# Squares of q as one ScalarE instruction per batch row, their row sums on VectorE

**Trace summary.** One profiled execution on the slowest core, in us unless ns is written; L12 is line 12 of the kernel. 1 busy time (PEld: TensorE's weight loads), 2 busy tenths in 40 slices (PEclk: granted clock), 3 DMA queues, 4 the chain that ended last, 5 costly groups with the idle time before them and its releaser, 6 DMA issues.

```text
span 788.3 us, 14378 instructions
## 1 busy us (share of the span) xinstructions
PE 680.3 (86%) x4502; PEld 592.3 (75%) x4502; DVE 622.3 (79%) x2067; ACT 445.3 (56%) x1483; POOL 428.1 (54%) x426
## 2 busy tenths in 40 slices
PE   5448999989889989798899998988998989298875
PEld 5347778778778878787697877887987878298875
DVE  3778989898979898989798989887989875445554
ACT  2324584848464858474748584746485767433221
POOL 3255575746565747565657574656475753434222
PEclk9669999999989999999999998999899999689997
DMA  7000000010000000100000000000000300000000
GB/s 268 4 1 28 2 14 16 1 41 0 2 27 2 2 27 1 42 0 2 27 2 4 25 1 2 0 2 0 1 2 2 160 2 2 1 1 14 15 8 21
DMA packets 5100, 15.19 MB, mean 19 GB/s; under 512 B 800, under 2 KB 2848, under 8 KB 4512
## 3 DMA queue, kind: packets, MB, share of 16 engines
q1 hardware_dynamic: 5024, 14.26, 5.4%
HBM read 13.21 MB, written 1.05 MB: 18 GB/s over the span
## 4 chain that ended last, share of the span: by engine, by line
PE 60%; DVE 24%; POOL 6%; issue 5%; ACT 3%; DMA 1%; POOLq 0%; ACTq 0%; SPq 0%; DVEq 0%
PE bank L489 9%; DVE zprod L1073 9%; PE bank L449 8%; PE bank L520 6%; PE bank L477 5%; PE bank L470 5%; DVE zsub L1077 5%; PE bank L716 4%; POOL sub L1402 3%; PE bank L578 3%; PE bank L624 3%; PE bank L585 3%; PE bank L508 2%; PE bank L703 2%; PE bank L498 2%
## 5 line engine op out<-in xcount | busy, mean ns | idle before, releaser
L1047 DVE SCALAR_TENSOR_TENSOR conv<-bank,w_conv,conv 128x256 f32<-128x256 f32 x288 | 130.5, 480 | 8.0 <-ACT conv L763 3.4
L1073 DVE TENSOR_TENSOR zprod<-sub,zsub 128x20 f32<-128x20 f32 (+15 forms) x512 | 111.7, 258 | 26.5 <-POOL sub L1402 26.5
L1425 POOL TENSOR_TENSOR HT<-zsub,cst 128x512 f32<-128x512 f32 x32 | 38.2, 1216 | 149.7 <-DVE zsub L1077 149.7
L489 PEld LDWEIGHTS bank<-HT,W 128*128 128x128 f32 x768 | 91.6, 192 | 10.4 <-issue 5.7
L489 PE MATMUL bank<-HT,W 128*128 128x64 f32 x768 | 91.4, 272 | 1.5 <-DVE W L1062 1.5
L763 ACT ACTIVATE conv<-bank,w_conv 128x256 f32<-128x256 f32 x96 | 45.2, 473 | 80.0 <-PE bank L449 79.8
L449 PE MATMUL bank<-xs_hi,w_hi 128*128 128x264 f32 x192 | 66.1, 344 | 20.5 <-DVE v_tok L1193 15.2
L1077 DVE TENSOR_REDUCE zsub<-zprod 128x4 f32<-128x20 f32 (+15 forms) x512 | 76.5, 188 | 0.0
L1402 POOL TENSOR_TENSOR sub<-coef 128x1024 f32<-128x1024 f32 x32 | 61.8, 1930 | 0.0
L1386 POOL TENSOR_TENSOR DT<-DT,cst 128x512 f32<-128x512 f32 x32 | 48.6, 1536 | 24.1 <-ACT DT L851 24.1
L879 ACT ACTIVATE gated<-gated,rms 128x128 f32<-128x128 f32 x128 | 39.2, 388 | 33.8 <-POOL rms L1392 33.8
(11 more groups left out here) (173 smaller groups left out, 2131.0 us busy)
## 6 DMA issues: line engine op xcount, KB each, us to landing
w_raw<-wqkvT SPq DMA_DIRECT2D x4, 768.0 KB, 4.6
wg_raw<-wgT SPq DMA_DIRECT2D x4, 512.0 KB, 3.9
wo_raw<-owT SPq DMA_DIRECT2D x4, 512.0 KB, 4.1
x_T<-xT SPq DMA_DIRECT2D x1, 1032.0 KB, 5.1
x_res<-xtok SPq DMA_DIRECT2D x2, 512.0 KB, 6.4
ff_all<-wgateT SPq DMA_DIRECT2D x1, 1024.0 KB, 4.7
ff_all<-wupT SPq DMA_DIRECT2D x1, 1024.0 KB, 6.8
ff_all<-wdownT SPq DMA_DIRECT2D x1, 1024.0 KB, 9.7
```

The source lines that it names most:

```text
L489: last = mm(bankH[b][:, h * HALF:(h + 1) * HALF], lhsT=W[:, lv, b, h], rhs=halves(HT[:, b, h:h + 1], lv, 1), start=True, stop=True)
L1047: stt(out=conv[:, m], in0=view[:, :, HALO - i:XW - i], scalar=w_conv[:, bj * TILES + m, TAPS - 1 - i:TAPS - i], in1=conv[:, m], op0=ALU.mu ...
L1073: tt(out=zprod[:, b, :, 0:t + 1], in0=sub[:, b, :, t, 0:t + 1], in1=zsub[:, b, :, 0:t + 1], op=ALU.mult).then_inc(z_prod.sem, 1)
```

**Timings so far.**

| what | value |
|---|---|
| device time, median of 3 | 794.63 us (788.88 to 795.23) |
| profiled execution, its own time | 790.12 us |
| profiled execution, span | 788.3 us |
| PE busy | 680.3 us (86%) |
| DVE busy | 622.3 us (79%) |
| ACT busy | 445.3 us (56%) |
| POOL busy | 428.1 us (54%) |
| chain that ended last | PE 60%, DVE 24%, POOL 6%, issue 5%, ACT 3% |

**Task.**

```python
qkv = _causal_dwconv_silu(x @ qkv_w.T, conv_w)
q, k, v = jnp.split(qkv, [H * DK, H * DK + HKV * DK], axis=-1)
q = q * rsqrt(sum(q * q, axis=-1, keepdims=True) + 1e-6) * DK ** (-0.5)
...
o = scan(step, S0, (q, k, v, alpha, beta))        # S <- a S + k (b (v - k S)),  o = q S
o = o * rsqrt(mean(o * o, axis=-1, keepdims=True) + EPS) * out_norm_w
return (o * silu(x @ g_w.T)).reshape(B, S, H * DV) @ o_w.T
```

**Change tried.** Per step and batch row, four squares in place with an accumulated sum each become one square of all 512 columns into the tile `sqq` (it shares its place with `Dd`), and VectorE sums it in rows, ahead of `join_w(1)`. The bank of the turned q is handed on after the square. Two waits keep `sqq` and `Dd` apart.

```diff
+        sqq = Dd
...
+        sqq_done = sig("sqq_done", 2)
...
-                "T": [(qss_done, chain, b + 1)], "K": [(ktok_done, build, 1)], "V": [(v_done, build, 1)],
+                "T": [(sqq_done, chain, b + 1)], "K": [(ktok_done, build, 1)], "V": [(v_done, build, 1)],
...
                     q_turned.wait(act, chain, b + 1)
                     eps_done.wait(act, last_step, 1)
                     bank = fill[FILL.index(f"T{b}") % 3]
-                    for h in range(GRP):
-                        last = fn(bank[:, h * P:(h + 1) * P], bank[:, h * P:(h + 1) * P], ACT.Square, accum_out=qss[:, b, h:h + 1])
-                    last.then_inc(qss_done.sem, 1)
+                    qss_done.wait(act, last_step, b + 1)
+                    supd_ready.wait(act, last_step, b + 1)
+                    fn(sqq[:, b].rearrange("p h d -> p (h d)"), bank[:], ACT.Square).then_inc(sqq_done.sem, 1)
...
                         supd_ready.wait(act, last_step, b + 1)
+                        qss_done.wait(act, chain, b + 1)
                         for h in range(GRP if not final(chain) else 0):
                             last = fn(Dd[:, b, h], bankH[b][:, h * D:(h + 1) * D], ACT.Copy, scale=tcol(T_EDEC, b, chain, h))
...
                     taps("q1")
                 if run:
+                    for b in range(B):
+                        sqq_done.wait(dve, chain, b + 1)
+                        eps_done.wait(dve, last_step, 1)
+                        nc.vector.tensor_reduce(qss[:, b], sqq[:, b], AX.X, ALU.add).then_inc(qss_done.sem, 1)
                     join_w(1)
```

**Effect.** The edit cost 2.2% of the run time.

| what | before | after |
|---|---|---|
| device time, median | 792.42 us (788.88 to 795.23, 4 runs) | 809.64 us (808.67 to 813.65, 4 runs) |
| profiled execution, its own time | 790.12 us | 813.65 us |
| profiled execution, span | 788.3 us | 811.9 us |
| DVE busy | 622.3 us | 645.7 us |
| ACT busy | 445.3 us | 433.3 us |

The kernel is slower: the ratio is 1.0217, with a 95% interval of 1.0156 to 1.0278, or 17.2 us between the medians. A fifth run of the changed kernel, not among these four, took 805.62 us. Every ratio in this document leaves out executions in a slower state, of which there was one, 800.96 us, among the ten of the first experiment's kernel.

The account below looks back on a forecast made before the run. TensorE's wait for W, delayed by VectorE's sums, was taken to set the loss: sixteen steps times 0.7 us is 11 us, 794.6 + 11 = 805.8 us; predicted 805 us, 8 times in 10 between 798 and 812.

Parts of the forecast that it names:

- ScalarE's saving: Squares of q on ScalarE: 1.0 us a step saved, little on the path, as earlier squares lengthen waits for TensorE.
- VectorE's price: Two row sums of 512 elements on VectorE, right before W of level 1: estimated at 1.2 us.
- Where it hits: TensorE's join with W of level 1: 0.7 us stall, passed to HT's copy, exponentials, GpSimd's masks and VectorE's substitution.
- W's slack: First half of W of level 1, done near 415.4 us: about 0.5 us to spare before TensorE joins.
- The way to a faster kernel that was named: W's slack larger in most steps, ScalarE's 1.0 us reaching TensorE in half: 787 us; faster by over 1%: 0.07.

Follow-up runs that it names:

- the first experiment's kernel: The changed kernel with only its two row sums moved behind the instructions making W of level 1; 793.69 us, ratio 1.0034 to the kernel before.

**Why the prediction was right on the way and low on the size.**

The main cause: the two row sums stand on VectorE right ahead of the W of level 1, TensorE needs that W as weights at once, and the join made late by it holds up all that follows, down to the substitution, so that nearly the whole 1.27 us of the sums lengthens every step. With the sums added to the kernel before and nothing else changed it took 809.5 us against 790.12 us; with the sums moved behind W the changed kernel took 793.69 us. TensorE's waits for W were 1.5 us in the kernel before, 13.8 us after the change, 13.7 us with the sums alone and 1.6 us with the sums behind W. With the sums behind W TensorE waited 13.4 us elsewhere, for VectorE's taps, and that cost little: GpSimd's masks started on time, 17.93 us into the step, against 18.99 us after the change.

- **ScalarE's saving is off the path: right.** The prediction said that ScalarE waits for TensorE at the tap of q1 and at the copy of HT, so that earlier squares only lengthen these waits. One square takes 0.60 us as estimated. With the squares changed and the sums left out, the time was 790.98 us, a ratio of 1.0014 (0.9993 to 1.0034), and the waits of ScalarE's lines for the taps and for the copies of HT grew by 14.3 us where 15.1 us were saved. Of the two waits that were named only the tap's grew in the step looked at, from 0.19 to 0.47 us; that at the copy of HT behind the join of level 1 stayed at 0.34 us, and the copies of the level before took its share.
- **VectorE's price: nearly right.** 1.2 us was estimated for the two sums from the products of the gram, and 1.27 us were measured. The Trainium skill (VectorE: DVE Perf Modes, the perf-mode tier table) puts the reduction in the 1x tier, with the fp32 product of two tensors. The traces agree: one such sum over 512 columns takes 676 ns in the kernel after, one product of the gram 685 ns in the kernel before.
- **Where it hits: right.** TensorE stalls at the join with W, and the copy of HT, the exponentials, GpSimd's masks and the substitution move with it.
- **W's slack: wrong, and this is the step that made the forecast low**, by most of what was missing. The prediction read 0.5 us of slack from TensorE's chain, which has the decay sums end at 415.93 us while the first half of W is done near 415.48 us (415.06 plus 0.415 us, the mean of one half). But W is the stationary operand (`lhsT`, the one that is loaded into TensorE as weights): it is wanted when its weights are loaded, not when its matmul can start. The kernel before, in that step:

```profile
415.54 0.39 PE L508 MATMUL bank<-Ll,strict_r 128*128 128x512 f32 x1
415.54 1.98 PEld L489 LDWEIGHTS bank<-HT,W 128*128 128x128 f32 x16
...
415.77 1.89 PE L489 MATMUL bank<-HT,W 128*128 128x64 f32 x16
```

The load of W began at 415.54 us, 0.06 us after the half was done and while the last matmul of the decay sums ran. The Trainium skill (TensorE: Matmul & The Clock Gate, Step-by-step: what each phase is for) says that weights of the next matmul are loaded ahead while the one before runs; the trace agrees. The matmuls followed at 415.77 us, not at 415.93, which is where the chain counts the earlier ones as ended. So there was at most 0.06 us of slack for the load. After the change the load had no lead left: it began together with the first matmul, at 433.90 us, and that matmul took 0.32 us where it had taken 0.22. The first matmul of the join, before and then after:

```profile
415.77 0.22 PE L489 MATMUL bank<-HT,W 128*128 128x64 f32 x1
```

```profile
433.90 0.32 PE L491 MATMUL bank<-HT,W 128*128 128x64 f32 x1 [0.78 <-DVE W L1065]
```

Counted from `v_tok`, which opens the step in both traces (401.23 us before, 418.41 us after), the delay goes like this:

| event | before, us after `v_tok` | after | later by |
|---|---|---|---|
| W starts | 13.83 | 15.02 | 1.19 |
| weights of the join load | 14.31 | 15.49 | 1.18 |
| the join's matmuls start | 14.54 | 15.49 | 0.95 |
| second copy of HT starts | 16.46 | 17.52 | 1.06 |
| GpSimd's masks start | 17.93 | 18.99 | 1.06 |
| substitution starts | 26.99 | 28.19 | 1.20 |

The rows behind the last two lines, GpSimd and the chain, of before and then of after:

```profile
419.16 3.08 POOL L1386 TENSOR_TENSOR DT<-DT,cst 128x512 f32<-128x512 f32 x2 [1.43 <-ACT DT L851]
```

```profile
428.22 1.36 DVE zprod L1073 x2
```

```profile
437.40 3.22 POOL L1393 TENSOR_TENSOR DT<-DT,cst 128x512 f32<-128x512 f32 x2 [1.29 <-ACT DT L853]
```

```profile
446.60 1.37 DVE zprod L1076 x2
```

0.95 us is lost at the start of the join, 0.11 us in its 16 matmuls, which took 2.00 us for 1.89 (nearly all of it in the first, whose weights were not loaded ahead), and the masks took 3.22 us for 3.08, 0.14 us more. Together it is 1.2 us a step where 0.7 us was forecast. Of the 1.19 us by which W came later, 0.95 + 0.11 = 1.06 us reached the end of the join, so the slack was worth 0.13 us and not 0.5. That is 0.36 of the missing 0.5 us a step; the other 0.14 us are the masks, which the forecast did not have and whose cause no run isolates. 15 steps with a next one to build make 15 x 1.2 = 18 us, 16 make 19 us, against 17.2 us measured and 11 us predicted. The predicted 805 us was low by 4.6 us, though the range of 798 to 812 us held the time. Some luck is in that: the forecast started from 794.63 us, a median of three runs, 2.2 us above the 792.42 us of the table, and the sum's 805.8 us was put down as 805. The loss itself was forecast at 11 us and measured at 17.2 us, and with the sums alone at 809.5 - 790.12 = 19.4 us.

- **The way to a faster kernel that was named** (an earlier copy of HT reaching TensorE, 8 us less) did not show: with the square alone nothing was gained.

What stays open is the small rest of the kernel with the sums behind W, 2.7 us by its ratio. Its step was 0.4 us longer than in the kernel before (40.29 and 39.91 us, both at a granted clock of 1.00); what in that step takes the 0.4 us was not tested.

**What to carry to other kernels.**

Moving work from an idle engine to a busy one is paid for at the place where it lands in the receiving engine's order: here the same 1.27 us of VectorE cost some 17 us ahead of an operand that TensorE waits for, and about 3 us behind it. A stall is not a loss by itself: behind that operand TensorE stood still about as long, 13.4 us, but nothing that the step's end hangs on came much later. To read the slack of an operand of a matmul, find whether it is the stationary one, and if so compare the producer's end with the start of the weight load, not with the start or the end of a neighbouring matmul: here the load gave 0.06 us, the end of the matmul ahead 0.5 us, and 0.13 us is what counted. What the giving engine saves is worth nothing while its next instructions wait for a third engine; its waits in the trace say so beforehand.

**What the runs showed of the hardware.**

The granted clock, the share of its full speed that TensorE was given, differs between steps and makes two profiles differ by more than the change does. From `v_tok` to `v_tok`, stretches of the same kind of step in the kernel before and then in the kernel after (stretch, us, busy us of PE, PEld, DVE, ACT, POOL, granted clock, DMA share, GB/s):

```profile
284.40:325.30 40.90, 36.77 (x248) 31.51 (x248) 36.76 (x125) 27.90 (x96) 25.56 (x23) 1.00 0.06 20
325.30:363.20 37.90, 35.30 (x244) 30.78 (x244) 33.76 (x126) 22.50 (x79) 22.13 (x22) 1.00 0.00 1
...
441.10:483.80 42.70, 38.86 (x245) 32.65 (x246) 37.01 (x126) 27.64 (x95) 27.11 (x25) 0.92 0.00 1
```

```profile
296.20:340.10 43.90, 39.79 (x250) 33.00 (x250) 38.53 (x127) 27.25 (x81) 26.80 (x25) 0.92 0.06 19
340.10:379.10 39.00, 36.20 (x249) 31.17 (x248) 35.48 (x126) 22.03 (x65) 20.70 (x21) 1.00 0.01 1
...
460.10:504.00 43.90, 39.79 (x251) 33.06 (x250) 38.59 (x127) 27.25 (x81) 26.82 (x25) 0.92 0.00 1
```

At equal clock a step is longer by 39.0 - 37.9 = 1.1 us (1.00 in both) or 43.9 - 42.7 = 1.2 us (0.92 in both), the price of the sums. Where the step of before had the full clock and that of after did not, 40.9 became 43.9 us, 3.0 us more. In the kernel after, in the step from 418.4 to 460.1 us, the granted clock was 1.00 from 453.00 to 453.60 us and 0.56 from 453.60 to 457.50 us. It fell from its upper level, 2.4 GHz, to its lower, 1.2 GHz, at about 453.6 us, right after TensorE had idled 2.24 us for `OT_lo`; matmuls of 512 columns that had started 0.23 us apart (453.34 and 453.57) were then 0.43 us apart (453.91 and 454.34):

```profile
453.00 0.51 PE L626 MATMUL bank<-wg_hi,xs_hi 128*128 128x512 f32 x1 [2.24 <-DVE OT_lo L1184]
453.34 0.39 PE L626 MATMUL bank<-wg_hi,xs_lo 128*128 128x512 f32 x1
453.57 0.54 PE L626 MATMUL bank<-wg_lo,xs_hi 128*128 128x512 f32 x1
453.91 0.63 PE L626 MATMUL bank<-wg_hi,xs_hi 128*128 128x512 f32 x1
454.34 0.63 PE L626 MATMUL bank<-wg_hi,xs_lo 128*128 128x512 f32 x1
```

The kernel before had the same idle time there and kept its clock in that step, so the idle time alone doesn't decide it:

```profile
434.62 0.50 PE L624 MATMUL bank<-wg_hi,xs_hi 128*128 128x512 f32 x1 [2.25 <-DVE OT_lo L1177]
```

This step has two counterparts, four steps earlier and four later, and all three agree (one profiled execution of each kernel):

| kernel | granted clock in the three steps | us from `v_tok` to `v_tok` |
|---|---|---|
| before | 1.00, 1.00, 1.00 | 39.89, 39.91, 39.90 |
| square alone | 1.00, 1.00, 1.00 | 39.89, 39.89, 39.87 |
| sums behind W | 1.00, 1.00, 1.00 | 40.29, 40.29, 40.29 |
| sums alone | 0.96, 0.96, 0.96 | 41.66, 41.67, 41.68 |
| after | 0.96, 0.96, 0.96 | 41.70, 41.71, 41.70 |

So in this step of the four the fall of the clock comes with the sums ahead of W, and the step loses 1.8 us and not 1.2. In other steps the kernel before had the lower clock, and over the whole span no such difference shows: the mean clock of the kernel after's runs lies between 0.931 and 0.951, and between the profiled runs of the kernel before and of the one with the sums alone, both at 0.939, the loss was just as large, 18.6 us. How the late join leads to the fall was not settled.
